# Reordering TensorE, ScalarE and the score pieces between layer 0 and the attention of layer 1

### Which function is being tuned?

```
xn = layernorm(x)
# layer 0: per token, scores between the 16 dimensions over the heads; a dense layer with a routed low-rank part
scores = einsum('bsdh,bseh->bsde', q, k) / sqrt(16); attn = softmax(scores)
x = x + einsum('bsde,bseh->bsdh', attn, v) + (xn @ W.T + b + routed low-rank part)
xn = layernorm(x)
# layer 1: causal attention with 32 heads, a routed low-rank part
q, k, v = heads(xn @ wq.T), heads(xn @ wk.T), heads(xn @ wv.T)
q, k = rope(q), rope(k)
scores = where(causal, einsum('bnth,bnsh->bnts', q, k) / sqrt(16), -inf)
x = x + (softmax(scores) @ v).reshape(...) @ wo.T + top-2 low-rank experts
```

### Which lines change?

Four things. (1) The early pieces go from 12 to 16: the first four of groups 0, 1 and 2, then the second four of group 0; `START` goes from 10 to 9 entries, so one piece of group 1 (its ninth) moves behind the first block. (2) TensorE turns k5 near the start of tile 6's value projection, turns tile 7's normalized rows (`turn2(T - 1)`) behind that projection, not in it, and places the pieces and the subtractions of k5, k6, k7 anew. (3) ScalarE takes k5's first copy ahead of tile 7's normalization, and k5's other copies and the first of k6 one place earlier. (4) VectorE reads 6 and 10 pieces around the last rotation, not 5 and 7.

```
-    ahead = ([("S", 0, n) for n in range(SECOND)] + [("S", 1, n) for n in range(HG)])[:EARLY]
+    ahead = [("S", u, n) for u in range(3) for n in range(HG)] + [("S", 0, n) for n in range(HG, SECOND)]
...
-EARLY, START = SECOND + HG, 10
+EARLY, START = 4 * HG, 9
...
-EARLY_AT = (0, 5, EARLY - 5)
+EARLY_AT = (0, 6, EARLY - 6)
...
             pe.wait_ge(S["stair_r"], 1)
-            early_pieces(2)
+            early_pieces(3)
             turn_job(q4)
-            project_k(T - 2, {1: lambda: sub2(T - 2), 7: lambda: sub_job(q4, 0), 9: piece, 11: lambda: sub_job(q4, 1)})
-            project_v(T - 2, {3: lambda: turn2(T - 1), 5: lambda: turn_job(k5), 9: lambda: sub_job(k5, 0)})
-            project_k(T - 1, {1: lambda: sub2(T - 1), 3: lambda: sub_job(k5, 1), 5: piece, 6: lambda: turn_job(k6), 8: piece,
-                              9: lambda: sub_job(k6, 0), 11: piece})
+            project_k(T - 2, {1: lambda: sub2(T - 2), 7: lambda: sub_job(q4, 0), 11: lambda: sub_job(q4, 1)})
+            project_v(T - 2, {1: lambda: turn_job(k5), 7: lambda: sub_job(k5, 0)})
+            turn2(T - 1)
+            sub_job(k5, 1)
             piece()
-            project_v(T - 1, {1: lambda: sub_job(k6, 1), 4: piece, 8: lambda: turn_job(k7), 9: piece, 11: lambda: sub_job(k7, 0)})
+            project_k(T - 1, {1: lambda: sub2(T - 1), 3: lambda: turn_job(k6), 4: piece, 7: lambda: sub_job(k6, 0), 8: piece,
+                              11: piece})
+            project_v(T - 1, {1: lambda: sub_job(k6, 1), 3: piece, 6: piece, 8: piece, 9: lambda: turn_job(k7)})
+            piece()
+            sub_job(k7, 0)
             early_pieces(2)
             sub_job(k7, 1)
-            early_pieces(1)
+            early_pieces(3)
...
             job(q4, 1)
             job(q4, 2)
+            job(k5, 0)
             normal(T - 1, 2)
-            job(k5, 0)
+            job(k5, 1)
             pair2(T - 1, 0)
-            job(k5, 1)
+            job(k5, 2)
             pair2(T - 1, 1)
-            job(k5, 2)
+            job(k6, 0)
             values(T - 2)
-            for k in range(3):
-                job(k6, k)
+            job(k6, 1)
+            job(k6, 2)
             for k in range(3):
                 job(k7, k)
             values(T - 1)
```

### What does the profiler show before the change?

How to read it: one execution, slowest core, us unless ns; L and a number is a source line. 1 busy time by engine, 2 the same in 40 slices (tenths; PEclk the granted TensorE clock), 3 DMA queues, 4 the chain that set the end, 5 groups by cost and what they waited for, 6 DMA issues and landing times.

```text
span 265.6 us, 4774 instructions; the slowest of 8 cores (258.9 to 265.6 us)
## 1 busy us (share of the span) xinstructions
PE 230.3 (87%) x1633; PEld 156.0 (59%) x1633; DVE 200.0 (75%) x492; ACT 128.6 (48%) x240; POOL 123.6 (47%) x125
## 2 busy tenths in 40 slices
PE   4569886999999999999888794669999999999974
PEld 1345655688767878778565652136665566566542
DVE  1577599799999998968899556747998999893101
ACT  2464871662746455360524353025664765866220
POOL 4008591796487879989240559800010101145000
PEclk9997996899999999999999798558999999999995
DMA  5987049410022202023159335571662673100002
GB/s 136 282 238 254 0 80 238 122 41 0 11 51 60 59 0 62 0 63 57 29 92 179 84 80 107 114 154 24 129 135 49 122 151 116 48 0 3 0 2 79
DMA packets 31112, 22.91 MB, mean 86 GB/s; under 512 B 22158, under 2 KB 25518, under 8 KB 30704
## 3 DMA queue, kind: packets, MB, share of 16 engines
q1 hardware_dynamic: 30400, 21.92, 34.1%
q0 software_dynamic: 688, 0.69, 1.4%
HBM read 17.91 MB, written 4.46 MB: 84 GB/s over the span
## 4 chain that ended last, share of the span: by engine, by line
PE 60%; DVE 19%; DMA 6%; issue 6%; ACT 4%; SPq 4%; POOL 0%; DVEq 0%; ACTq 0%
PE ps L576 22%; PE ps L794 8%; PE ps L746 8%; PE ps L774 7%; PE ps L582 4%; DVE ps L1175 3%; DMA raw<-in_w0r 3%; PE ps L684 2%; PE ps L588 2%; DMA k_stk<-kparts 2%; PE ps L834 2%; SPq L353 2%; PE ps L780 1%; DVE stat L1134 1%; DMA kparts<-part 1%
## 5 line engine op out<-in xcount | busy, mean ns | idle before, releaser
L1097 ACT ACTIVATE probs<-ps 128x1024 f32<-128x1024 f32 (+3 forms) x64 | 43.8, 708 | 45.4 <-PE ps L774 30.5
L1409 DVE CUSTOM_DVE_ANT_0 masked<-ps,stair 128x512 bf16<-128x512 f32 x64 | 42.0, 687 | 14.1 <-PE ps L746 13.5
L746 PE MATMUL ps<-k_stk,q_stk 96*128 96x512 bf16 x96 | 35.4, 419 | 7.9 <-DMA k_stk<-part 4.1
L554 POOL TENSOR_SCALAR_AFFINE_SELECT probs<-probs 128x512 f32<-128x512 f32 x16 | 10.2, 635 | 64.5 <-ACT probs L1097 64.5
L490 POOL TENSOR_TENSOR prod_qk<-qkv 128x1024 f32<-128x1024 f32 x16 | 37.9, 2378 | 4.2 <-DVE ps L1193 3.2
L501 POOL TENSOR_TENSOR prod_av<-pe,qkv 128x1024 f32<-128x1024 f32 x15 | 35.7, 2398 | 7.5 <-ACT pe L982 7.5
L774 PE MATMUL ps<-q_stk,k_stk 98*128 98x256 bf16 (+5 forms) x256 | 32.0, 241 | 0.0
L461 POOL TENSOR_TENSOR rstd<-vare,neg_half 128x1 f32<-128x1 f32 x16 | 8.8, 550 | 42.4 <-DVE vare L1139 39.4
L774 PEld LDWEIGHTS ps<-q_stk,k_stk 98*128 98x128 bf16 x256 | 20.9, 101 | 11.6 <-issue 3.1
L794 PE MATMUL ps<-probs,vpad 128*32 128x256 f32 (+5 forms) x512 | 23.9, 306 | 0.0
L957 ACT CAST part<-ps 128x512 bf16<-128x512 f32 x30 | 17.5, 584 | 12.8 <-PE ps L588 6.2
(11 more groups left out here) (178 smaller groups left out, 523.2 us busy)
## 6 DMA issues: line engine op xcount, KB each, us to landing
kparts<-part SPq DMA_DIRECT2D x16, 192.0 KB, 3.4
xs<-in_x SPq DMA_DIRECT2D x8, 256.0 KB, 6.5
k_stk<-kparts SPq DMA_DIRECT2D x4, 384.0 KB, 4.8
k_stk<-kparts SPq DMA_DIRECT2D x11, 128.0 KB, 4.4
k_stk<-kparts SPq DMA_DIRECT2D x7, 192.0 KB, 4.3
raws<-in_wq SPq DMA_DIRECT2D x4, 256.0 KB, 5.5
raws<-in_wff SPq DMA_DIRECT2D x4, 256.0 KB, 7.9
raws<-in_wk SPq DMA_DIRECT2D x1, 1024.0 KB, 9.1
```

Of the source, the lines that this page charges most:

```text
L746: te.matmul(bank, q_stk[u % NSTK][0:KR, h, qt * P:(qt + 1) * P], k_stk[u % NSTK][0:KR, h, kh * HALF:(kh + 1) * HALF], start=True, stop=Tru ...
L1097: sc.activation(probs[:, n % P_RING, :, q0:QS], src, ACT.Exp, scale=SM_SCALE).then_inc(S["x_read"], 1)
L1409: v.tensor_tensor_reduce(masked[:, k % 2, :], src, stair[:, :], 1.0, -3.0e38, ALU.add, ALU.max, col).then_inc(S["s_read"], 1)
```

### How long did it take before?

| | before |
|---|---|
| median of 3 runs, us | 267.51 (265.91 to 267.66) |
| profiled execution: its own time, us | 267.36 |
| span of the slowest core (core 4), us | 265.6 |
| TensorE matmul busy | 230.3 us, 87% |
| VectorE busy | 200.0 us, 75% |
| ScalarE busy | 128.6 us, 48% |
| GpSimd busy | 123.6 us, 47% |
| mean granted TensorE clock, core 4 | 0.931 |

### What happened to the run time?

Faster: a run takes 0.85% less time than it did.

| | before | changed |
|---|---|---|
| median, us (8 runs each, alternating) | 266.93 (265.91 to 267.66) | 264.35 |
| ratio, with 95% interval | | 0.9915 [0.9885, 0.9944] |
| span of the slowest core of the profile (core 4 in both), us | 265.6 | 262.5 |
| spans of the 8 cores, mean, us | 262.66 | 261.02 |
| TensorE matmul busy, core 4, us | 230.3 | 228.7 |

The median of the changed kernel is over all eight runs; one of them, at 282.48 us, was disturbed (one die at a lower clock) and is left out of the ratio.

A forecast was written before the change was run, and what follows sets the result against it. The prediction took one latency chain ahead of the TensorE-bound attention, from the last tile's second layernorm to the first block, as the bound; 2.2 + 1.0 + 0.6 = 3.8 us, kept as 3.3, gave 264.2 us, range 261.9 to 266.6.

The forecast's parts named there:

- warmer: Ahead of tile 7, TensorE would be less idle (2.31 us idle before) and so at a better clock; no size given.
- Term 1: Ahead of the attention: k5 turned before the normalization lets tile 7's first copy start near 148.7, not 150.90; 2.2 us gained.
- The give-back: Tile 7's transposes about 0.4 us later behind tile 6's value projection; the tenth piece waits for a bank until k7's rotation.
- Term 2: At the first block: group 1's piece no longer waits ahead of it for the transfer ending at 175.13; about 1.0 us.
- Term 3: In the attention: three more pieces done before the first block, at about 0.22 us each, save 0.6 us.
- the strongest way to slower: Sixteen early pieces behind VectorE's 0.7 us reads delay k7 by over 2.2 us, TensorE stays at half clock longer: 269.0 us.

### Why the total came out right and the terms did not

The words used below: k5 and k7 are the keys of tiles 5 and 7, each turned by TensorE and split by ScalarE copies; k7 is the last. "The normalization" is tile 7's second layernorm. A piece is a 128x512 block of scores that only gives row maxima; an early piece runs between the last projections. Shift rows are the 4 KB that carry a group's row maxima to its queries. The first block is the first 128 keys for which the attention's scores are computed, and the last split copy is VectorE's last copy of the finished output heads, ahead of the last projections.

The forecast was 264.2 us, and 264.35 was measured; the direction and the size of the whole held. It was a sum of three terms, 2.2 + 1.0 + 0.6 us, less 0.5 for caution. Each names a real effect, but none had the size or the reach that it was given. That the total came within 0.15 us is in part luck: the terms were too large on most cores or were lost again, and what filled the gap, cores that no longer fall to half clock, was named in the forecast ("warmer") and given no price.

**The main cause is the new order of TensorE and ScalarE.** With it, but without the four added early pieces and with the piece of group 1 still ahead of the first block, the kernel took 265.89 us, a ratio of 0.9926 [0.9900, 0.9952], 2.0 us. With this order undone, the changed kernel went from 0.9915 to 0.9950 [0.9923, 0.9976]; not all of that need be the order, since VectorE still read a sixth piece ahead of k7's rotation in that run, which made k7's first transfer 0.36 us later on the cores at the full clock.

**Term 1, k7's first copy 2.2 us earlier, was mis-sized, because it was read from one core.** The forecast took 150.90 less 148.7 from core 4, the slowest, and put it down to ScalarE's wait for k5's transpose. On that core the copy did come 2.15 us earlier, 1.80 us counted from the normalization. But core 4 was one of two cores whose granted clock had fallen to half behind TensorE's 2.31 us of idleness ahead of tile 7's transposes; these took 1.11 us there and 0.66 on core 1, at the full clock. On the six cores at the full clock, k7's first transfer was issued 12.57 us behind the normalization before and 12.13 after: 0.44 us gained. On the two others it had been 14.0 to 14.2, so they gained 1.8 and 2.0. The change fills the idleness with the rest of tile 6's value projection, and in the five profiles with the new order none of 40 cores lost the clock there; in the three with the old order 9 of 24 did. The time is that of the slowest of eight cores, and in all three profiles with the old order the slowest core was one of those that had fallen. Over the runs timed, the slowest core was 3.0 us above the mean of the cores before, 2.0 us with the new order by itself, and 1.3 and 1.7 us in the two measurements of the changed kernel. Counted to the first block, the cores at the full clock stood 27.7 us behind the normalization before, the two others 29.0, and all eight 26.7 with the new order by itself. So the reordering works in two ways: 0.4 us at k7's first transfer and about 1 us at the first block on every core, and no core left behind at half clock there.

The Trainium skill, on the page "TensorE: Matmul & The Clock Gate" (The HAM clock gate), says that the clock is throttled by default, that activity releases it, and that the monitor runs freely and is not reset when a kernel starts. By that rule the same idleness may or may not cost a core its clock, and the traces agree: TensorE was busy 1.69 us of the same 4 on core 4 and 1.70 on core 1, and only core 4 went to half clock.

**The give-back was foreseen but not priced.** The forecast named two delays and still took the whole 2.2 us as net. The first, tile 7's transposes behind all of tile 6's value projection, was put at 0.4 us; at the full clock they start 1.50 us behind the normalization, not 0.87, so 0.63 later. The second is that the tenth early piece would have to wait for VectorE ahead of k7's transposes. It does: on core 1 the rotation came 1.49 us earlier and the transposes 0.44, so 1.05 us went. With the tenth piece moved behind the projection, k7's first transfer was issued 0.81 us earlier. That did not bring the first block forward: the time from the issue of group 0's shift rows to the first block grew from 3.10 to 3.97 us. Behind k7's keys, then, another thing sets the first block. The 4 KB of shift rows are issued behind group 1's second half of keys, and took 2.7 to 4.0 us from issue to the first block in the changed kernel. On core 4 the keys issued just ahead of them, 64 KB at 168.31, landed at 172.98, and the first block started at 173.00. That the keys ahead of them make them late was argued, not tried.

The Trainium skill's page "DMA: Bandwidth & Descriptors" (Rules for kernel authors) says that transfers under 64 KB pay mostly overhead. The trace fits it: 4 KB took 3.95 us on core 4, against 4.74 for 64 KB of group 1's keys before. But it does not part a fixed cost from time spent behind the keys.

**Term 2, 1.0 us from group 1's ninth piece behind the first block, was about right where it acts and wrong in the total.** From the issue of the shift rows to the first block, 4.21 us became 3.10 in the changed kernel (3.40 when it was run again), and 3.62 with the move alone, so 0.6 to 1.1 us. But the move alone on the kernel before gave a ratio of 0.9985 [0.9962, 1.0007], and undoing it in the changed kernel gave 0.9839 [0.9815, 0.9863] against the changed kernel's 0.9915 and 0.9896: 1.5 to 2.0 us faster without it. The two were not timed side by side, and the size is uncertain: by each one's median less that of its own kernel before it is 0.4 to 1.4 us, by the mean span of the cores in the profiles 0.7 to 0.8.

The step that failed is that time gained at the first block is kept to the end. The piece runs later instead, and the pieces around it come in another place of the plan: TensorE idled 0.41 and 0.73 us in two stretches of the attention where it idled 0.17 and 0.50 without the move, the first while VectorE, busy 4.88 of 5.00 us, still had group 1's maxima to finish. From the first block to the last split copy 70.00 us became 71.62 and 71.20; less the time lost to the half clock in the first 10 us, 67.7 became 68.9 and 68.8. With the move alone on the kernel before, the same stretch went from 68.92 to 69.64, so the loss is there too.

The rest of the loss in the changed kernel lies in the last projections: from that copy to the end 17.70 us became 18.19 and 18.43. All eight cores fall to half clock there with the move, three without it; but with the move alone on the kernel before none of the eight did, so this part does not come from the move by itself.

**Term 3, 0.6 us for three pieces done early, pointed the right way and was too small.** Four pieces more ahead of the attention shortened it by 1.25 us (68.93 to 67.68 in the stretch just described, with the ninth piece of group 1 ahead of the first block in both), 0.31 each, not the 0.22 of the forecast. In the change as made, this gain is hidden by the cost of term 2.

**What was called the strongest way to slower did not come.** Sixteen pieces in order behind VectorE did delay k7's transposes, but by less than the reordering had gained.

What stays open: why the last projections fall to half clock on eight cores in one plan and on none, three or four in others. This bears on 0.5 to 0.7 us of the mean.

### What carries over to other kernels?

Read a stage on every core before taking a price from it: in all three profiles of the old order the slowest core was one whose clock had fallen, and its rows mix a cost that all cores pay with one that only it pays. Filling a TensorE idle stretch on the way to the last tile was worth more here than the wait that it shortened, since it also took a slow core out of a time that is a maximum. And a piece moved from ahead of the first block to behind it is only postponed; price it where it lands, by undoing the move by itself in the finished kernel.

### What did the runs show of the hardware that was not expected?

- The clock falls on some cores and not on others behind the same idleness. After 2.31 us of idleness 9 of 24 cores were at half clock at the next matmuls and 15 were not, in the same programs; those 9 were about 1.5 us later.
- Four cores of one die can share a granted clock between the two levels: 0.81 for about 6 us at 57 us on cores 0 to 3, in both profiles from the second chip and in none of the other six.
- The end of the kernel has another such place, and there the plan counts. In the last projections 4 of 8 cores fell in the kernel before, and none when only group 1's ninth piece was moved behind the first block; 24 of 24 in the two profiles of the changed kernel and the one with its old order, but 4 of 8 with its tenth early piece moved; 3 of 8 with its ninth piece of group 1 back ahead of the block; and 4 of 8 with the new order by itself. Ahead of them TensorE waits in part for the last heads: it is busy 2.25 and 2.71 of 4 us in these windows of core 1 of the changed kernel, and of the one with group 1's piece back ahead of the block:

```profile
252.00:256.00 4.00, 2.25 (x40) 1.45 (x39) 0.56 (x3) 0.75 (x2) 0.00 (x0) 1.00 0.00 0
256.00:259.00 3.00, 2.58 (x7) 1.46 (x5) 0.81 (x2) 0.37 (x1) 0.00 (x0) 0.50 0.00 0
```

```profile
249.00:253.00 4.00, 2.71 (x47) 1.77 (x45) 0.56 (x3) 0.78 (x3) 0.00 (x0) 1.00 0.00 0
253.00:256.00 3.00, 2.04 (x9) 1.19 (x8) 0.69 (x2) 0.74 (x2) 0.00 (x0) 1.00 0.00 0
```

The last projections run at half clock in the first and at full clock in the second; from the last split copy to the end these cores took 18.3 and 17.4 us.
